# Two local attentions and two gated MLPs run as one block, linear attention divided anew over the engines, attention without its unread products

## The chip, the cores and the metric

The kernel runs on one core of a Trainium2 chip. Five engines work side by side: PE (TensorE) multiplies matrices, DVE (VectorE) and POOL (GpSimd) do elementwise work, ACT (ScalarE) does activations and copies, SP (SyncE) issues the DMAs. They wait for each other by semaphores. The time is the device time of one execution in microseconds, lower is better.

## The reference

A decoder of two layers on x of 32 sequences x 128 tokens x 128 features, float32. Each part is added to x, and the sum is normalized over the features:

```
x = norm(x + attention(x))            # 16 heads, one K and V for all of them
x = norm(x + cross_attention(x, ctx)) # 16 heads, causal
x = norm(x + local(x))                # two layers of: local attention, then gated MLP
x = norm(x + latent_attention(x))     # latent KV, rope, causal
x = norm(x + linear_attention(x, ctx))# relu features, k'v and q'(k'v) / q'sum(k')
x = norm(x + experts(x))              # 4 transformer layers, the best 2 per sequence weighted
```

The parts that the change touches, cut down (eight heads of 64 in the local attention, `shift_token` moves half of the features by one token):

```
h = shift_token(x); q, k, v = split(h @ wqkv)
q, k = rotary_xpos(l2norm(q) * qs, l2norm(k) * ks)
x = x + softmax(8 * q @ k.T + band) @ v @ wo
h = norm(shift_token(x)) * lg + lb
a, g = split(h @ w1 + b1)
x = x + (a * gelu(g)) @ w2 + b2
```

```
q, k, v = (norm(t @ w) * gamma + beta for t, w in ...)
q, k, v = relu(q) + 1e-6, (relu(k) + 1e-6) * mask, v * mask
kv = einsum('bhnd,bhne->bhde', k, v)
att = q @ kv / (q @ k.sum(1) + 1e-6)
out = norm(att @ dense_w + dense_b) * gamma + beta
```

## The kernel before

x lies in SBUF as `X` for the whole run, tokens in the partitions, B = 32 sequences side by side; a group is G = 4 sequences, there are NG = 8 groups. The program is a row of blocks. In a block every engine has its own instruction stream, and at the end of a block all engines meet before the next begins. Inside a block the order is written by hand as a software pipeline: `pipeline(eng, n, depth, step)` calls `step(k, p, on)` for k = 0 to n + depth - 2, `on[d]` says whether item k - d exists, and the middle steps are a loop on the engine. Waits name a semaphore and a count. `part.close()` raises the counts by what a part has used, so that the next part can count from 0.

**Attention** (class `Attention`, lines 549 to 777) is used six times: two in the first layer, four in the experts. Its stages follow each other by lags in items (sequences): scores at lag 3 (L599), logits at lag 5 (L615), the mix with V at lag 6 (L657), later the transposes and the output. Scores need operands stacked by DMA (L507, L508), three chunks of two sequences deep. While the pipeline fills (logits of an item exist, but the last stage has none yet, four steps) `keep_up` at L586 makes PE multiply six times into the logits' bank before it makes the logits. Nobody reads these products; the logits overwrite them.

**Local attention** (`local_attention`, L1063) and **gated MLP** (`gated_mlp`) are functions, called in turn for the two layers. The local attention has a block of presets (tables of cos and sin times the scales at L1081 to L1084, memsets) and a block with its pipeline of 32 items, depth 6 on DVE. POOL copies the input (L1100), PE turns it (L1174) and projects it (L1125), DVE divides (L1322) and adds the result to X (L1331). The MLP has a block with 8 groups: POOL copies (L1370), PE shifts (L1390), DVE copies back (L1432) and makes the statistics (L1009 to L1023), POOL the power (L1060), DVE normalizes (L1034), PE turns (L1406), ACT scales (L1423), PE makes both halves (L1399, L1401), ACT the Gelu (L1418), DVE gates (L1457), PE projects (L1382), DVE adds (L1449). The MLP's buffers share the arena with those of the local attention.

**Linear attention** (L1730) has a block of 8 groups. DVE makes q and k positive (L1858, L1859), POOL masks v and k (L1770, L1774), PE makes kv (L1823), DVE masks it (L1893), PE makes att (L1794), DVE divides and spreads it over a diagonal in four products, one for each sequence of the group (L1877), PE sums the spread (L1811) and projects it (L1802), DVE adds the bias (L1884), normalizes the output (L1009 to L1034) with a power from POOL (L1060), POOL scales by gamma (L1780), DVE adds beta (L1899) and adds to X (L1903).

## Time and profile before

| what | value |
| --- | --- |
| median of 3 runs | 3039.3 us (3034.78 to 3045.13) |
| the profiled execution | 3035.4 us |
| its span, first to last instruction | 3033.5 us |
| busy: PE, DVE, ACT, POOL | 2523.3, 2085.3, 1720.0, 1795.1 us |
| busy share: PE, DVE, ACT, POOL | 83, 69, 57, 59% |
| mean granted TensorE clock | 0.930 of 2.4 GHz |
| local attentions | 458 to 794 and 893 to 1230 us |
| gated MLPs | 794 to 893 and 1230 to 1330 us |
| linear attention | 1798 to 1933 us |

The profile is one execution, taken by the hardware profiler. Line numbers such as L1877 are those of the kernel before. In a row of the order of time the first number is the start in us from the span's start, the second the time that the group of equal instructions took; square brackets give the idle time of that engine just before, and who ended it. The granted clock is a share of 2.4 GHz; its other level is 1.2 GHz, shown as 0.50.

### The profile page before, as it was taken

How to read it: one execution, taken by the hardware profiler on the slowest of the kernel's cores; microseconds unless marked ns; L12 is line 12 of the kernel's file. 1: busy time of each engine (PE TensorE's matmuls, PEld its weight loads, DVE VectorE, ACT ScalarE, POOL GpSimd, SP SyncE). 2: the span in 40 equal slices, each digit the busy share in tenths (PEclk: the TensorE clock that was granted, in tenths of full speed). 3: DMA queues.
4: the chain of work that ended last, by engine and by line, in shares of the span. 5: the costliest groups of instructions: out<-in, count | busy, mean ns of one | idle time of the engine just before them, and what ended most of it. 6: DMA issues, size and time to landing. Idle time of an engine off the chain costs nothing. (4 is left out here: it accounts for less than half of the span.)

```text
span 3033.5 us, 70970 instructions
## 1 busy us (share of the span) xinstructions
PE 2523.3 (83%) x22064; PEld 1736.5 (57%) x22064; DVE 2085.3 (69%) x5153; ACT 1720.0 (57%) x3422; POOL 1795.1 (59%) x2157
## 2 busy tenths in 40 slices
PE   7879968999779999776999745589689988988983
PEld 4545645766546666543677543366456656655653
DVE  3764656777557777456777688677758767775876
ACT  4654566777427777321666550367357656745754
POOL 3744646666226666136988462276657657765764
PEclk9989989999999999998999868799899999999997
DMA  4221210000000000000000000022013102202201
GB/s 154 93 76 60 68 34 1 0 0 0 1 0 1 0 0 0 1 17 0 1 0 0 21 9 0 21 78 77 17 44 99 51 21 81 90 1 65 95 16 28
DMA packets 101695, 100.24 MB, mean 33 GB/s; under 512 B 10192, under 2 KB 98576, under 8 KB 100880
## 3 DMA queue, kind: packets, MB, share of 16 engines
q1 hardware_dynamic: 101520, 98.04, 9.9%
q8 instruction: 93, 1.52, 0.2%
q14 instruction: 82, 0.67, 0.1%
HBM read 17.06 MB, written 2.10 MB: 6 GB/s over the span
## 5 line engine op out<-in xcount | busy, mean ns | idle before, releaser
L722 DVE TENSOR_REDUCE small<-banks 128x8 f32<-128x1024 f32 x384 | 465.5, 1218 | 177.4 <-PE banks L599 175.6
L565 POOL CAST blocks<-stack 32x512 fp32r<-32x512 f32 x768 | 474.7, 618 | 92.1 <-PE banks L615 36.5
L677 ACT ACTIVATE ring<-banks 128x1024 f32<-128x1024 f32 x384 | 393.6, 1025 | 181.2 <-PE banks L615 174.3
L1060 POOL TENSOR_TENSOR small<-small,C 128x4 f32<-128x4 f32 (+1 forms) x128 | 156.5, 1223 | 403.0 <-DVE small L1023 398.9
L615 PE MATMUL banks<-blocks,stack 128*128 128x512 f32 x768 | 307.1, 478 | 23.1 <-ACT ring L677 11.8
L1236 ACT ACTIVATE arena<-banks,arena 128x128 f32<-128x128 f32 x512 | 192.3, 462 | 128.8 <-DVE arena L1313 128.8
L657 PE MATMUL banks<-ring 128*32 128x128 f32 x6144 | 212.5, 280 | 3.7 <-ACT ring L694 1.9
L1125 PE MATMUL banks<-W,arena 128*128 128x512 f32 x384 | 202.5, 611 | 2.6 <-ACT arena L1271 2.6
L657 PEld LDWEIGHTS banks<-ring 128*32 128x32 f32 x6144 | 160.1, 111 | 74.9 <-issue 44.6
L528 POOL TENSOR_TENSOR arena<-arena,ring 128x256 f32<-128x256 f32 x192 | 140.3, 736 | 92.3 <-PE banks L615 53.1
L1113 POOL TENSOR_TENSOR arena<-arena,C 128x16 f32<-128x16 f32 x64 | 186.0, 2907 | 12.8 <-DVE arena L1339 12.4
L615 PEld LDWEIGHTS banks<-blocks,stack 128*128 128x128 f32 x768 | 126.4, 196 | 75.4 <-ACT ring L677 65.2
L599 PE MATMUL banks<-stack 32*128 32x128 f32 x3072 | 131.7, 288 | 43.4 <-DMA stack<-arena 24.5
L1136 PEld LDWEIGHTS banks<-arena 128*128 128x128 f32 x1024 | 123.9, 191 | 70.0 <-ACT arena L1262 56.0
L1292 DVE TENSOR_TENSOR arena<-banks,arena 128x512 f32<-128x512 f32 x128 | 88.4, 691 | 105.1 <-ACT arena L1229 105.1
L599 PEld LDWEIGHTS banks<-stack 32*128 32x128 f32 x3072 | 104.7, 190 | 91.7 <-issue 48.1
L559 POOL TENSOR_TENSOR small<-small 128x16 f32<-128x16 f32 x192 | 45.8, 239 | 182.4 <-DVE small L732 182.3
L1136 PE MATMUL banks<-arena 128*128 128x65 f32 x1024 | 141.1, 281 | 11.2 <-ACT arena L1262 9.6
L939 DVE TENSOR_REDUCE mx<-banks 128x4 f32<-128x512 f32 x128 | 88.0, 688 | 79.2 <-PE banks L862 79.2
L1105 POOL TENSOR_TENSOR arena<-arena 128x512 f32<-128x512 f32 x64 | 83.4, 1304 | 98.8 <-DVE arena L1297 93.3
L862 PE MATMUL banks<-stack 128*128 128x512 f32 x384 | 135.9, 463 | 0.0
L2059 PE MATMUL banks<-W,arena 128*128 128x128 f32 x1024 | 129.7, 288 | 6.5 <-ACT arena L2086 6.5
(285 smaller groups left out, 6623.1 us busy)
## 6 DMA issues: line engine op xcount, KB each, us to landing
stack<-ring SPq DMA_DIRECT2D x384, 128.0 KB, 2.1
stack<-arena SPq DMA_DIRECT2D x192, 128.0 KB, 2.1
W<-experts SPq DMA_DIRECT2D x4, 1220.0 KB, 5.8
W<-weights SPq DMA_DIRECT2D x1, 4422.0 KB, 16.4
ring<-ctx_t SPq DMA_DIRECT2D x16, 256.0 KB, 2.8
blocks<-small SPq DMA_DIRECT2D x192, 16.0 KB
X<-x SPq DMA_DIRECT2D x4, 512.0 KB, 6.0
out<-X SPq DMA_DIRECT2D x8, 256.0 KB, 2.3
```

Of the source, the lines that this page charges most:

```text
L528: pool.tensor_tensor(part, part, m.SHI[:, t.slot, which], ALU.subtract).then_inc(s.lo_ready.sem, 1)
L565: pool.tensor_copy(m.QB[rows, t.par, :, j, :], m.Qd[rows, t.slot, :, t.half].bitcast(F32)).then_inc(s.blocked.sem, 1)
L599: last = pe.matmul(m.ps[j][:, r * S:(r + 1) * S], m.Qd[rows, t.slot, r, t.half], m.Kd[rows, t.slot, r, t.half], start=not causal, stop=Tru ...
L615: last = pe.matmul(m.ps[4 + a][:, :], m.Kd[:, t.slot, 2 * u + a, t.half], m.QB[:, t.par, 2 * u + a].rearrange("p j s -> p (j s)"), start=n ...
L657: last = pe.matmul(m.ps[6][32 * j:32 * j + 32, r * S:(r + 1) * S], m.VS[:, r * HU + j, :], m.PTS[:, (2 * t.at + r // 2) % 3, r % 2, j * S: ...
L677: act.activation(m.PTS[:, (2 * t.at + u) % 3], m.banks[:, 4:6, :], ACT.Exp, scale=scale).then_inc(s.exped.sem, 1)
L722: dve.tensor_reduce(m.mxs[:, t.par, 2 * u:2 * u + 2, :], m.banks[:, 2 * u:2 * u + 2, :].rearrange("p j (r s) -> p j r s", r=NU), AXX, ALU. ...
L1060: pool.tensor_tensor(m.rv[:, p, 0:n], m.ve[:, p, 0:n], m.c("minus_half")[:, 0:n], ALU.pow).then_inc(s.rstd.sem, 1)
L1113: pool.tensor_tensor(fields.RN[:, 1 - p, :], fields.SS.rearrange("p i h -> p (i h)"), m.c("minus_half")[:, 0:2 * LH], ALU.pow).then_inc(s. ...
L1125: pe.matmul(m.ps[bank][:, :], fields.HT[:, q, :], wqkv[:, at * LH * LD:(at + 1) * LH * LD], start=True, stop=True).then_inc(done.sem, 1)
L1136: last = pe.matmul(m.ps[7 if u == 0 else 2][:, c * (LD + 1):(c + 1) * (LD + 1)], fields.PT[:, u, c * S:(c + 1) * S], fields.V[:, q, 2 * c ...
L1236: last = act.activation(fields.PR[:, u, c * S:(c + 1) * S], m.ps[4 + u][:, c * S:(c + 1) * S], ACT.Exp, bias=fields.bias[:, u, c:c + 1], s ...
```

## The change

- The local attention and the gated MLP become classes with one method for each engine, and the four parts (attention, MLP, attention, MLP) run in one block, each engine going from one part to the next without meeting the others. Where a part needs results of the one before, it waits for counts of `added`. All tables are made in one block ahead of them. The MLP's buffers move out of the arena into `ring` and `XTA`.
- The MLP's first group is handed over to the attention's last steps: shift on PE and statistics on DVE in step B + 1, normalization on DVE in step B + 2, transposes on PE and scaling on ACT in step B + 3.
- Linear attention: the spread of each group's fourth sequence goes to POOL, which can't read the matmul banks, so ACT copies that sequence first (`AT`); the normalization of the output goes from DVE to ACT, its mean, and the addition of beta, to POOL. The pipeline is one step deeper, and the output's buffer `ON` is doubled.
- `Attention` loses `keep_up`.

```diff
 class Attention: tensor
-        FILLING = 6
-        def keep_up(n):
-            for _ in range(n):
-                pe.matmul(m.ps[4][:, :], m.causal_bf[:, :], bcast(m.ident_bf[:, :], 1, HU), start=True, stop=True,
-                          skip_group_check=True)
         def logits(t, u):
             pe.wait_ge(*s.exped(2 * t.b + u))
-            if filling:
-                keep_up(FILLING)
...
+class LocalAttention:
+    def hand_over(self, program, eng):
+        bases = self.s.mark()
+        self.close()
+        program(eng)
+        self.s.back_to(bases)
+    def gpsimd(self, pool):
+            if on[0]:
+                if isinstance(k, int) and self.previous is not None:
+                    pool.wait_ge(*s.added(1 - NG if k < 2 else 0))
+                if not isinstance(k, int) and self.previous is not None:
+                    pool.wait_ge(*s.added(0))
+    def tensor(self, pe):
+            if isinstance(k, int) and k == 2:
+                pe.wait_ge(*s.added(0))
...
+            if isinstance(k, int) and k == B + 1:
+                self.hand_over(self.following.first_shift, pe)
+            if isinstance(k, int) and k == B + 3:
+                self.hand_over(self.following.first_turn, pe)
+    def scalar(self, act):
+            if isinstance(k, int) and k == B + 3:
+                self.hand_over(self.following.first_turned, act)
+    def vector(self, dve):
+            if isinstance(k, int) and k == B + 1:
+                self.hand_over(self.following.first_stats, dve)
+            if isinstance(k, int) and k == B + 2:
+                self.hand_over(self.following.first_norm, dve)
...
+class GatedMlp:
+    def stats(self, dve, k, p):
+        dve.wait_ge(*s.x_shifted(k + 1))
+        dve.tensor_copy(f.XS[:, p, :, 64:D], m.ps[0][:, 0:G * 64].rearrange("p (j d) -> p j d", j=G)
+                        ).then_inc(s.shift_in.sem, 1)
+        dve.wait_ge(*s.shift_in(k + 1))
+        dve.wait_ge(*s.x_turned(k - 1))
+        ln_stats(dve, m, s, k, p, G, lambda j: f.XS[:, p, j, :], 1e-5)
+        x = m.X[:, dyn(k * G, G), :]
+        dve.tensor_tensor(x, x, bcast(m.w(f"f{self.d}_b2"), 1, G), ALU.add).then_inc(s.biased.sem, 1)
+    def gpsimd(self, pool):
+        def step(g, p, on):
+            pool.wait_ge(*s.xn_ready(g - 1))
+            pool.wait_ge(*s.added((g + 1) * G - B))
+            pool.tensor_copy(f.XS[:, p], m.X[:, dyn(g * G, G), :]).then_inc(s.xs_ready.sem, 1)
+            rstd_on(pool, m, s, g, p, G)
+        pipeline(pool, NG, 1, step)
+    def tensor(self, pe):
+            if on[0]:
+                self.shift(pe, k, p)
+            if isinstance(k, int) and k == 1:
+                pe.wait_ge(*s.added(0))
...
+        pipeline(pe, NG, 3, step, 1)
...
 def linear_attention: gpsimd
+                if on[1]:
+                    g, q = k - 1, 1 - p
+                    pool.wait_ge(*s.at_copied(g + 1))
+                    pool.wait_ge(*s.zm_ready(g + 1))
+                    pool.wait_ge(*s.at_turned(g - 1))
+                    pool.tensor_tensor(spread[q][:, :, G - 1],
+                                       bcast(f.AT.rearrange("p (h e) -> p e h", h=H), 3, HD),
+                                       bcast(f.ZM[:, G - 1], 1, HD), ALU.mult).then_inc(s.last_spread.sem, 1)
+                if on[4]:
+                    pool.wait_ge(*s.fin_norm(k - 3))
+                    pool.tensor_tensor(f.ON[:, p], f.ON[:, p], bcast(m.w("y_gamma"), 1, G),
+                                       ALU.mult).then_inc(s.fin_scaled.sem, 1)
+                    pool.wait_ge(*s.fin_scaled(k - 3))
+                    pool.tensor_tensor(f.ON[:, p], f.ON[:, p], bcast(m.w("y_beta"), 1, G),
+                                       ALU.add).then_inc(s.fin_based.sem, 1)
                 if on[3]:
-                    rstd_on(pool, m, s, g, 1 - p, G)
+                    ln_scales(pool, m, s, k - 3, 1 - p, G)
 def linear_attention: scalar
+                if on[1]:
+                    act.wait_ge(*s.z_added(k))
+                    act.wait_ge(*s.last_spread(k - 1))
+                    act.activation(f.AT[:, :], m.ps[4][:, (n2 - 1) * N:(n2 - 1) * N + D], ACT.Copy
+                                   ).then_inc(s.at_copied.sem, 1)
+                if on[3]:
+                    c = k - 3
+                    act.wait_ge(*s.added(c - 1))
+                    ln_finish(act, m, s, c, 1 - p, G, lambda j: f.O[:, j, :],
+                              lambda j: f.ON[:, 1 - p, j, :]).then_inc(s.fin_norm.sem, 1)
 def linear_attention: vector
-                    for j in range(G):
+                    for j in range(G - 1):
...
-                if on[3]:
-                    ln_apply(dve, m, s, c, q, G, lambda j: f.O[:, j, :],
-                             lambda j: f.ON[:, j, :]).then_inc(s.fin_norm.sem, 1)
-                    dve.wait_ge(*s.fin_scaled(c + 1))
-                    dve.tensor_tensor(f.ON[:, :, :], f.ON[:, :, :], bcast(m.w("y_beta"), 1, G),
-                                      ALU.add).then_inc(s.fin_based.sem, 1)
-                    dve.wait_ge(*s.fin_based(c + 1))
-                    x = m.X[:, dyn(c * G, G), :]
-                    dve.tensor_tensor(x, f.ON[:, :, :], x, ALU.add).then_inc(s.added.sem, 1)
-                    dve.wait_ge(*s.added(c + 1))
+                if on[4]:
+                    dve.wait_ge(*s.fin_based(k - 3))
+                    x = m.X[:, dyn((k - 4) * G, G), :]
+                    dve.tensor_tensor(x, f.ON[:, p], x, ALU.add).then_inc(s.added.sem, 1)
```

The instruction order on DVE where the first local attention ends and the MLP begins, before (L1322 divides, L1331 adds to X, L1432 is the MLP's shifted copy):

```order
L1322 TENSOR_TENSOR arena<-banks,rs 128x4x64
L1331 TENSOR_TENSOR X<-banks,X 128x128 x2
L1093 UNCONDITIONAL_BRANCH
L1427 UNCONDITIONAL_BRANCH
L1432 COPY arena<-banks 128x4x64
L1009 BN_STATS small<-arena 128x6 x4
L1013 TENSOR_TENSOR small<-small 128x4
L1014 TENSOR_TENSOR small<-small 128x4
L1015 SCALAR_TENSOR_TENSOR small<-small 128x4
```

The same place on DVE now (L1353 divides, L1362 adds to X, L1430 is the shifted copy, L1027 normalizes):

```order
L1353 TENSOR_TENSOR arena<-banks,rs 128x4x64
L1430 COPY ring<-banks 128x4x64
L1002 BN_STATS small<-ring 128x6 x4
L1006 TENSOR_TENSOR small<-small 128x4
L1007 TENSOR_TENSOR small<-small 128x4
L1008 SCALAR_TENSOR_TENSOR small<-small 128x4
L1013 SCALAR_TENSOR_TENSOR small<-small 128x4
L1016 SCALAR_TENSOR_TENSOR small<-small 128x4
L1436 TENSOR_TENSOR X<-X,W 128x512
L1362 TENSOR_TENSOR X<-banks,X 128x128
L1350 RECIPROCAL rs<-banks 128x4
L1353 TENSOR_TENSOR arena<-banks,rs 128x4x64
```

The copy, the statistics and the bias of the MLP's group 0 stand ahead of the attention's last three additions; the normalization follows after the last division, ahead of the last two.

The order on DVE in the loop of linear attention, before, from the masked products to the next group's first product (L1893 masks kv, L1034 normalizes, L1899 adds beta, L1903 adds to X, L1858 begins the next step):

```order
L1893 TENSOR_TENSOR ring<-banks,C 128x288 x2
L1030 SCALAR_TENSOR_TENSOR small<-small 128x4
L1034 TENSOR_SCALAR ring<-ring,small 128x128 x4
L1899 TENSOR_TENSOR ring<-ring,W 128x512
L1903 ISA
L1903 TENSOR_TENSOR X<-ring,X 128x512
L1904 REGISTER_ALU
L1858 ISA
L1858 TENSOR_SCALAR ring<-arena 128x512
```

The same stretch on DVE now (L2003 masks kv, L2008 adds to X, L1963 begins the next step):

```order
L2003 TENSOR_TENSOR ring<-banks,C 128x288 x2
L2008 ISA
L2008 TENSOR_TENSOR X<-ring,X 128x512
L1963 ISA
L1963 TENSOR_SCALAR ring<-arena 128x512
```

And POOL in that loop now (L1850 and L1854 mask v and k, L1862 is the spread, L1867 gamma, L1870 beta, L1053 the power, L1040 the mean):

```order
L1850 TENSOR_TENSOR ring<-arena,W 128x4x128
L1852 REGISTER_ALU
L1853 REGISTER_ALU
L1854 TENSOR_TENSOR ring<-ring 128x512
L1861 REGISTER_ALU
L1862 TENSOR_TENSOR arena<-ring 128x8x128
L1866 REGISTER_ALU
L1867 TENSOR_TENSOR ring<-ring,W 128x512
L1870 TENSOR_TENSOR ring<-ring,W 128x512
L1052 REGISTER_ALU
L1053 TENSOR_TENSOR small<-small,C 128x4
L1040 TENSOR_TENSOR small<-small 128x4
```

DVE keeps only the addition to X there; POOL has three more products and the mean in each step.

## Rows read from the trace of the kernel before

**Rows 1.** Busy time by stage: bounds, length, PE, PEld, DVE, ACT, POOL, clock, DMA

```profile
794.00:893.00 99.00, 79.50 (x336) 48.82 (x336) 54.28 (x161) 23.97 (x33) 16.08 (x16) 0.91 0.00 0
1798.00:1933.00 135.00, 64.36 (x352) 45.67 (x352) 103.75 (x234) 18.52 (x20) 38.13 (x40) 0.73 0.00 1
```

**Rows 2.** Order of time, end of the first local attention and begin of the MLP

```profile
783.93 1.11 PE L1219 MATMUL banks<-W,arena 128*128 128x128 f32 x8
...
788.64 0.18 DVE L1319 RECIPROCAL rs<-banks 128x4 f32<-128x4 f32 x1 [3.09 <-PE banks L1136]
...
793.88 0.29 DVE L1331 TENSOR_TENSOR X<-banks,X 128x128 f32<-128x128 f32 x1 [2.65 <-PE banks L1219]
...
800.29 1.11 DVE L1034 TENSOR_SCALAR arena<-arena,small 128x128 f32<-128x128 f32 x4
...
804.52 1.92 PE L1399 MATMUL banks<-arena,W 128*128 128x512 f32 x2
804.76 0.42 DVE L1432 COPY arena<-banks 128x256 f32<-128x256 f32 x1 [3.36 <-PE banks L1390]
```

**Rows 3.** Order of time, PE at the end of the first MLP

```profile
889.51 2.94 PE L1382 MATMUL banks<-W,arena 128*128 128x128 f32 x24 [0.89 <-DVE arena L1457]
...
894.91 0.33 PE L1174 MATMUL banks<-C,arena 128*128 128x128 f32 x1 [2.46 <-POOL arena L1100]
...
895.88 3.28 PE L1125 MATMUL banks<-W,arena 128*128 128x512 f32 x4 [0.64 <-ACT arena L1271]
```

**Rows 4.** Order of time, linear attention, two full steps and the end

```profile
1838.37 1.53 POOL L1770 TENSOR_TENSOR ring<-arena,W 128x512 f32 x1
...
1841.49 0.28 DVE L1866 TENSOR_SCALAR ring<-banks 128x32 f32<-128x32 f32 x2
1841.74 1.04 POOL L1774 TENSOR_TENSOR ring<-ring 128x512 f32<-128x512 f32 x1 [1.83 <-DVE ring L1859]
...
1843.45 4.62 DVE L1877 TENSOR_TENSOR arena<-banks,ring 128x1024 f32<-128x1024 f32 x4
...
1850.34 0.82 DVE L1893 TENSOR_TENSOR ring<-banks,C 128x288 f32<-128x288 f32 x2
...
1854.99 1.27 DVE L1903 TENSOR_TENSOR X<-ring,X 128x512 f32 x1 [0.17 <-DVE ring L1899]
...
1857.31 0.28 DVE L1866 TENSOR_SCALAR ring<-banks 128x32 f32<-128x32 f32 x2
...
1903.26 0.29 DVE L1866 TENSOR_SCALAR ring<-banks 128x32 f32<-128x32 f32 x2 [0.21 <-DVE X L1903]
...
1931.50 0.69 DVE L1903 TENSOR_TENSOR X<-ring,X 128x512 f32<-128x512 f32 x1
```

**Rows 5.** Order of time, an expert's attention while it fills

```profile
2250.84 2.77 PE L586 MATMUL banks<-ident_bf,causal_bf 128*128 128x512 bf16 x6
...
2253.04 1.41 PE L615 MATMUL banks<-blocks,stack 128*128 128x512 f32 x2
...
2257.52 1.45 PE L586 MATMUL banks<-ident_bf,causal_bf 128*128 128x512 bf16 x6 [0.35 <-ACT ring L677]
...
2258.62 0.82 PE L615 MATMUL banks<-blocks,stack 128*128 128x512 f32 x2
...
2260.56 0.73 PE L615 MATMUL banks<-blocks,stack 128*128 128x512 f32 x2
...
2268.11 0.60 SPq L508 DMA_DIRECT2D stack<-arena  x1
...
2271.88 0.67 PE L599 MATMUL banks<-stack 32*128 32x128 f32 x16
```

**Rows 6.** The page's DMA issues: count, size, median us from issue to landing

```profile
stack<-ring SPq DMA_DIRECT2D x384, 128.0 KB, 2.1
```

**Rows 7.** Busy time by stretch in the same fill, columns as in rows 1

```profile
2253.00:2255.00 2.00, 1.46 (x4) 0.65 (x2) 0.61 (x2) 0.51 (x1) 0.49 (x2) 0.52 0.47 154
2255.00:2257.00 2.00, 1.43 (x19) 0.96 (x19) 0.04 (x1) 1.17 (x2) 0.60 (x1) 1.00 0.56 182
```

More of the change, by code:

```diff
@@ new lines, in step @@
+                for i in range(4):
+                    last = pe.transpose(m.ps[3][:, i * S:(i + 1) * S], fields.ON[:, i * S:(i + 1) * S],
+                                        m.c("ident"))
+                last.then_inc(s.on_turned.sem, 1)
+            if on[2]:
+                pe.wait_ge(*s.q_ready(b + 1))
+                pe.wait_ge(*s.k_ready(b + 1))
+                pe.wait_ge(*s.pt_ready(2 * b))
+                pe.wait_ge(*s.exped(2 * b))
+                for w in range(2):
+                    pe.matmul(m.ps[4 + w][:, :], m.ident_bf[:, :], bcast(m.band_bf[:, :], 1, W),
+                              start=True, stop=False, skip_group_check=True)
+                for i in range(W):
+                    for w in range(2):
+                        rows = slice(64 * w, 64 * w + 64)
+                        last = pe.matmul(m.ps[4 + w][:, i * S:(i + 1) * S], fields.QT[rows, i, :],
+                                         fields.KT[rows, i, :], start=False, stop=i == W - 1,
+                                         skip_group_check=True)
+                last.then_inc(s.scored.sem, 1)
@@ new lines, in step @@
+            if on[3]:
+                pe.wait_ge(*s.pt_ready(2 * c + 2))
+                if on[2]:
+                    pe.wait_ge(*s.v_ready(b + 1))
+                pe.wait_ge(*s.divided(2 * c))
+                mix(q, 1)
+            if on[4]:
+                pe.wait_ge(*s.ot_ready(e + 1))
+                for i in range(4):
+                    last = pe.matmul(m.ps[3][:, 0:D], fields.OT[:, i * S:(i + 1) * S], wo[:, i * D:(i + 1) * D],
+                                     start=i == 0, stop=i == 3)
+                last.then_inc(s.projected.sem, 1)
@@ L2324, in program @@
     normalize(nc, m, s, keep_to=m.XR)
-    with nc.Block() as block:
-        @block.sync
-        def _(sp):
-            sp.wait_ge(rest_loaded, 16)
+    m.rest_loaded = rest_loaded
+    local_presets(nc, m, s)
+    parts = []
     for d in range(DEPTH):
-        local_attention(nc, m, s, d)
-        gated_mlp(nc, m, s, d)
+        parts += [LocalAttention(m, s, d, previous=parts[-1] if parts else None), GatedMlp(m, s, d)]
+        parts[-2].following = parts[-1]
+    run(nc, s, parts)
     with nc.Block() as block:
```

734 lines of the change are left out of this document (362 added, 372 removed).

## The prediction

> **What bounds the kernel now.** I read the page first (busy shares and their 40 slices), then the busy time by stage, then the order of time at the places that the change touches. The page's chain of waits says nothing here: it covers only the last normalization. No engine is full over the span (PE leads with 83%), so each stage has its own limit. The gated MLP is a chain of short steps: in its 99 us DVE is busy 54, ACT 24 and POOL 16 us, and the granted clock is 0.91 [rows 1]. Linear attention holds DVE 104 of 135 us, PE 64, POOL 38, ACT 19, at clock 0.73 [rows 1]: DVE sets its pace. In the first steps of an attention PE is the limit, and part of its work there is a product that nobody reads.
>
> **A. Local attention to gated MLP (twice).** Before, the MLP's first instructions wait for the end of the block. DVE adds the last sequence at 793.88 (to 794.17), the first group is normalized until 801.4, turned, and the first wide product runs at 804.52 [rows 2]. Now group 0 (sequences 0 to 3, added long before) is shifted and its statistics are made while the attention drains. PE's shift stands behind its product of 783.93, so at about 785.1; DVE's part (copy to bias, 796.1 to 798.8 before, 2.7 us) fits into the 3.09 us in which DVE waited before 788.64 [rows 2]. Queued behind it is the addition of sequence 29, which now comes at 788.5; PE's transposes for the next sequence wait for it, some 0.4 us. The normalization (1.3 us with its small operation) goes after the division and holds up the addition of sequence 30, for which PE waits: 1.0 us on the path, less the slack of the first delay. The last addition so ends at about 795.2 instead of 794.2. PE then turns group 0 (0.6 us, behind its last product), ACT scales it (0.8 us), and the first wide product starts at about 796.8 instead of 804.52: 7.7 us. The second group's shifted copy, at 804.76 before, comes at 796.1: 8.6 us. The MLP's chain goes by whichever of these ends last in its step; I take 8.0, so 16.0 for both. The MLP's table load on ACT (first Gelu) stays covered by the product it waits for. Bounds: 5.5 us each (if the shift had to wait until all that DVE has queued is through, 2.5 us more) to 9.5 (8.6 and 1 us less at the low clock).
>
> **B. MLP to the second local attention (once).** PE ends its last projection at 889.51 + 2.94 = 892.45; the second attention's first transpose ran at 894.91 and its first projection at 895.88 [rows 3]. Between them stood the last addition, the block's end, six table products and the copy of the input. The copy is now made early by POOL, so the transpose follows at 892.5: 2.4 us. Nothing that waits for the whole MLP (bank 7, POOL from its third step) is needed before that. Before the first attention six more table products (0.1 us apart) stand against one block less: 0. Bounds 1 to 3.
>
> **C. Linear attention.** A full step of DVE lasts 1857.31 - 1841.49 = 15.8 us [rows 4]. Gone from it: one of four spread products (4.62 / 4 = 1.15 us) and all between the end of the masked products, 1850.34 + 0.82 = 1851.16, and the addition at 1854.99, that is 3.83 us: the normalization (now ACT), both waits for POOL, and the addition of beta (now POOL) [rows 4]. Added: one small product, 0.1. That gives 10.9. The addition of 1854.99 took 1.27 us beside a POOL product, the one of 1931.50 alone 0.69 [rows 4]: POOL now has more to run beside DVE's SBUF products, for which I add 0.3: 11.2 us. Steps: from the third group's start on there are five full ones (before 15.5 on average), now one of 10.3 (nothing to add to X yet) and four of 11.2, 55.1 us instead of 77.3; the two steps before are shorter by one spread each, 2.2. So the last group's start, at 1903.26 before, comes 24.4 us earlier. The tail lasted 1931.50 + 0.69 - 1903.26 = 28.9 us. Now its last three groups go one behind another over POOL and ACT: power and mean 1.3, ACT 1.65 (four in the pace of 0.41), gamma and beta 2 x 1.26 and hand-overs, 5.5 us a group. The first of them can start 7.5 us after the last group's start, so 7.5 + 3 x 5.5 + 0.7 = 24.7 us, 4.2 less. C saves 28.6 us.
> POOL's own load in a step: 0.2 + 2 x 1.04 + the spread + 2 x 1.26 + 1.2 for power and mean. No row shows a POOL product of 1024 elements; twice the 512-element rows gives 2 x 1.04 to 2 x 1.53 (the highest in this stage); I take 2.4, so 8.4, and 9 with hand-overs, below 11.2. The spread hides beside DVE's own three (3.5 us). Bounds for C: 18 us (POOL or contention makes the step 13.3) to 36 (9.9, with PE at the full clock and no contention).
> The Trainium skill, "GPSIMD Engine Reference", section on performance pitfalls, says that GpSimd pays about half more per element where it reads SBUF with a step over 8 bytes; AT is read across heads, 8 floats apart. By it the spread would cost up to 3.6 us and POOL 10.2 in a step, still under 11.2: the sum stays. The trace has no such read in this stage.
>
> **D. Six attentions without the unread products.** Four steps of each lose six products. In the expert attention of 2245 they run from 2250.84; the logits wait behind them until 2253.04: 2.2 us at the low clock. The next six stand from 2257.52 on, the logits follow 1.1 us later, and PE has no gap in that step but 0.35 us [rows 5]. So at most 2.2 + 3 x 1.1 = 5.5 us. What is late next: the loads of sequences 6 and 7. They may start when the logits that end at 2260.56 + 0.73 = 2261.3 are done; POOL, ACT and SP then work in turn until the sixth load is issued at 2268.11 + 0.60, and it lands 2.1 us later [rows 5, 6]. So 9.5 us from logits to scores, where the PE took until 2271.88, 10.6 [rows 5]. With two unread batches less in those steps PE alone would need 8.4, and the load decides: 1.1 of the 2.2 us is kept. 2.2 + 1.1 + 1.1 = 4.4 us an attention; for the causal one, where PE sets the pace in all steps, 5.5. Together 5 x 4.4 + 5.5 = 27.5.
> Against it stands the clock. The products also kept PE busy: granted clock 0.52 in 2253 to 2255, 1.00 from 2255 on [rows 7]. Now PE pauses for the first exponential 2.2 us earlier, having been busy for less time, and a stretch at the low clock costs about 2 us of a fill step (its products, 3.75 us a step, take twice as long). I count half of the attentions with one such stretch, 0.9 us each: 5.5 us off. D saves 22. Bounds: 4 (the clock stays low for two steps everywhere) to 33 (nothing else late, all 5.5).
> The Trainium skill, "TensorE: Matmul & The Clock Gate", section "Why this matters for your kernels", advises to keep TensorE busy to get past the low clock, which speaks against taking filler out. By it every attention would pay and D come near its lower bound; it is rival 1.
>
> **The sum.** 16.0 + 2.4 + 28.6 + 22 = 69 us, from the profiled execution's 3035.4 (span 3033.5): 2966. The median of the runs shown is 3039.3, 0.13% above the profiled one; I put 1 us on for that and forecast 2967.
>
> **Rivals.**
> 1. The clock takes the gain of D. For it: the rows at 0.52 above; against: it rose in one step, and PE is near full without the filler. D gives 4: 2985.
> 2. POOL becomes the bound of linear attention: its step reaches 13.3 us. For: POOL goes from 5.4 to 9 us of work, and products slow each other (1.27 against 0.69). C gives 18: 2978.
> 3. The upper ends: more of PE's work at the full clock in MLP and linear attention, whose clocks are 0.91 and 0.73. A 19, C 34, D 27: 2954.
> 4. Slower: PE at half clock beyond the fill. An item's 3.75 us of products then cost 7.5, in a pace of 4.2: 3.3 us lost each. The gains without the clock, 74.5, are used up from 3.8 items per attention on; at five in each of six, 99 us are lost: 3060. Against: PE, then full without a pause, got its clock back within 5 us in every fill of this trace.
> 5. The hand-over brings nothing (A and B 0, waits for the previous part still order all) and D little: 3004.
>
> **How the numbers follow.** Forecast 0.56, rival 1 0.18, rival 2 0.12, rival 3 0.09, rival 4 0.03, rival 5 0.02. The forecast's own range is 2955 to 2979. The range for 8 in 10 reaches from rival 3 past rival 1: 2945 to 2994. All but rival 4 are faster by over 0.3% (9 us, about what can be told from no change); I leave 0.02 for a sum of small losses between: faster 0.95, same 0.02, slower 0.03.
>
> **What would show it.** A: DVE's shifted copy of group 0 before the last three additions, and the first wide product within 2.5 us of the last addition. B: no gap over 0.5 us on PE at the MLP's end. C: DVE steps of 11.2 us, POOL's spread 2.1 to 3.1 us, the stage at about 105 us instead of 134. D: the first logits 2.2 us earlier against the scores, scores of the seventh sequence 4.4 earlier, clock over 0.9 from the third step. I am wrong where a full step of linear attention is over 13 us, where the attentions' fills are no shorter, or where the MLP's first product still comes 10 us behind the last addition.

## The result, and the profile after

The changed kernel takes 2961.3 us (median of 4 runs, 2953.24 to 2964.5) against 3042.2 beside it: 0.9739 of before, 95% interval 0.9722 to 0.9756. The forecast was 2967. The profiled execution took 2964.3 us, its span of 2962.5 us is 71.0 shorter than before, and the steps of the forecast add up to 69. By the ratio the change is worth 79 us (74 to 85), so some 8 us lie between other executions than the two profiled ones, and the table can't place them. All times below are from such traces, one for each run; where a term is compared, the same two instructions were looked up in each.

| step | forecast | in the two traces |
| --- | --- | --- |
| A, attention to MLP, twice | 16.0 | 7.9 + 7.0 = 14.9 |
| B, MLP to second attention | 2.4 | 2.6 |
| C, linear attention | 28.6 | 132.9 - 103.7 = 29.2 |
| D, six attention fills | 22 | 246.3 - 221.2 = 25.1 |
| fill of the first local attention | - | 2.9 lost |

A is counted from the last input transpose of a local attention to the MLP's first wide product (44.45 us before in both), B from the MLP's last pair of wide products to the next attention's first input transpose, C from the first positive product to the last addition, D from an attention's first scores to its first addition: this stretch, in which the pipeline has not yet filled, is called a fill below. For the local attention the fill is the time from its first to its fifth input transpose.

Busy time by stage after, the first MLP and linear attention, columns as in [rows 1]:

```profile
793.50:882.00 88.50, 75.83 (x332) 46.84 (x331) 49.80 (x143) 23.95 (x33) 14.04 (x15) 0.96 0.00 0
1778.90:1882.70 103.80, 59.48 (x352) 41.84 (x352) 77.30 (x184) 33.10 (x60) 67.53 (x64) 0.76 0.01 1
```

DVE's work in linear attention fell from 104 to 77 us and POOL's rose from 38 to 68: DVE is still the busier one, by little. The order of time where the first local attention ends, after (L1362 adds to X, L1430 is the MLP's shifted copy, L1491 its first wide product):

```profile
783.95 0.42 DVE L1430 COPY ring<-banks 128x256 f32<-128x256 f32 x1 [0.16 <-PE banks L1410]
786.54 0.28 DVE L1362 TENSOR_TENSOR X<-banks,X 128x128 f32<-128x128 f32 x1
...
790.26 0.28 DVE L1362 TENSOR_TENSOR X<-banks,X 128x128 f32<-128x128 f32 x1
...
793.20 0.29 DVE L1362 TENSOR_TENSOR X<-banks,X 128x128 f32<-128x128 f32 x1 [2.66 <-PE banks L1243]
...
795.07 1.02 PE L1491 MATMUL banks<-arena,W 128*128 128x512 f32 x2
795.27 0.42 DVE L1430 COPY ring<-banks 128x256 f32<-128x256 f32 x1 [1.78 <-PE banks L1410]
```

Group 0's copy stands ahead of the last three additions, and the wide product follows 1.6 us behind the last one, 10.35 before [rows 2]. At the MLP's end PE goes on without a gap, where it had 2.46 us [rows 3]:

```profile
879.73 2.40 PE L1475 MATMUL banks<-W,ring 85*128 85x128 f32 x20
881.97 0.27 PE L1198 MATMUL banks<-C,arena 128*128 128x128 f32 x1
```

A full step of linear attention, 11.1 us between the first two rows of L1971 (10.75 between the next two) where [rows 4] has 15.8, and the last addition:

```profile
1832.79 0.29 DVE L1971 TENSOR_SCALAR ring<-banks 128x32 f32<-128x32 f32 x2 [0.74 <-PE banks L1887]
1833.06 1.03 POOL L1854 TENSOR_TENSOR ring<-ring 128x512 f32<-128x512 f32 x1
1833.79 0.85 DVE L1977 TENSOR_TENSOR ring<-ring,C 128x512 f32<-128x512 f32 x1
1834.76 3.48 DVE L1986 TENSOR_TENSOR arena<-banks,ring 128x1024 f32<-128x1024 f32 x3
1834.86 2.14 POOL L1862 TENSOR_TENSOR arena<-ring 128x1024 f32<-128x1024 f32 x1 [0.77 <-DVE ring L1977]
...
1843.92 0.29 DVE L1971 TENSOR_SCALAR ring<-banks 128x32 f32<-128x32 f32 x2 [1.17 <-PE banks L1887]
...
1854.67 0.29 DVE L1971 TENSOR_SCALAR ring<-banks 128x32 f32<-128x32 f32 x2 [1.80 <-PE banks L1887]
...
1881.97 0.69 DVE L2008 TENSOR_TENSOR X<-ring,X 128x512 f32<-128x512 f32 x1 [5.60 <-POOL ring L1870]
```

The expert attention of [rows 5], after (L594 scores, L608 logits):

```profile
2196.86 1.12 PE L594 MATMUL banks<-stack 32*128 32x128 f32 x16 [2.29 <-DVE small L715]
...
2198.30 1.20 PE L608 MATMUL banks<-blocks,stack 128*128 128x512 f32 x2
...
2206.03 1.19 PE L608 MATMUL banks<-blocks,stack 128*128 128x512 f32 x2
...
2215.42 0.53 PEld L594 LDWEIGHTS banks<-stack 32*128 32x128 f32 x16 [0.27 <-DMA stack<-arena]
```

The first logits stand 17.1 us behind the first scores (2181.24), before 19.4 (2253.04 - 2233.63), and the scores of the seventh sequence 34.2 instead of 38.25. But the clock is worse than in [rows 7]:

```profile
2196.00:2198.00 2.00, 1.12 (x16) 0.96 (x16) 1.25 (x2) 0.00 (x0) 1.92 (x4) 0.70 0.03 8
...
2204.00:2206.00 2.00, 2.00 (x33) 1.36 (x32) 1.48 (x3) 1.02 (x1) 1.24 (x2) 0.50 0.43 142
2206.00:2208.00 2.00, 1.82 (x22) 1.03 (x18) 0.13 (x1) 1.34 (x2) 0.70 (x2) 0.74 0.03 8
```

The granted clock is 1.2 GHz for some 10 us from PE's wait of 2.29 us on; before it was for 6.8.

### The profile page after: what moved, and what is told of

It reads as the page before. It is cut to its first block and busy times, and to the rows that moved or that the text cites. A ratio compares the mean times of both kernels' runs of the same rounds, so it can differ in the third digit from the quotient of the medians.

```text
span 2962.5 us, 70730 instructions
## 1 busy us (share of the span) xinstructions
PE 2487.6 (84%) x21920; PEld 1720.6 (58%) x21920; DVE 2058.6 (69%) x5105; ACT 1733.1 (59%) x3462; POOL 1822.9 (62%) x2178
## 5 line engine op out<-in xcount | busy, mean ns | idle before, releaser
L670 ACT ACTIVATE ring<-banks 128x1024 f32<-128x1024 f32 x384 | 393.2, 1024 | 146.7 <-PE banks L608 139.6
L1053 POOL TENSOR_TENSOR small<-small,C 128x4 f32<-128x4 f32 (+1 forms) x128 | 157.6, 1231 | 375.3 <-DVE small L1016 370.9
L608 PE MATMUL banks<-blocks,stack 128*128 128x512 f32 x768 | 310.4, 483 | 21.9 <-ACT ring L670 11.1
L594 PE MATMUL banks<-stack 32*128 32x128 f32 x3072 | 133.9, 292 | 44.0 <-DMA stack<-arena 26.6
L608 PEld LDWEIGHTS banks<-blocks,stack 128*128 128x128 f32 x768 | 126.8, 199 | 69.7 <-ACT ring L670 62.9
L594 PEld LDWEIGHTS banks<-stack 32*128 32x128 f32 x3072 | 106.6, 193 | 94.5 <-issue 46.1
L1125 POOL TENSOR_TENSOR arena<-arena 128x512 f32<-128x512 f32 x64 | 83.6, 1306 | 113.6 <-DVE arena L1328 105.3
L1129 POOL TENSOR_TENSOR arena<-arena 128x512 f32<-128x512 f32 x64 | 83.3, 1301 | 86.9 <-DVE arena L1328 86.9
```

The lines of the kernel that those rows point to most:

```text
L594: last = pe.matmul(m.ps[j][:, r * S:(r + 1) * S], m.Qd[rows, t.slot, r, t.half], m.Kd[rows, t.slot, r, t.half], start=not causal, stop=Tru ...
L608: last = pe.matmul(m.ps[4 + a][:, :], m.Kd[:, t.slot, 2 * u + a, t.half], m.QB[:, t.par, 2 * u + a].rearrange("p j s -> p (j s)"), start=n ...
L670: act.activation(m.PTS[:, (2 * t.at + u) % 3], m.banks[:, 4:6, :], ACT.Exp, scale=scale).then_inc(s.exped.sem, 1)
L1053: pool.tensor_tensor(m.rv[:, p, 0:n], m.ve[:, p, 0:n], m.c("minus_half")[:, 0:n], ALU.pow).then_inc(s.rstd.sem, 1)
```

## The experiments

Twelve runs follow, each beside the kernel before in the same group: ten new kernels, the changed kernel again, and one of the ten again. Ratios are to the kernel before.

**Parts alone.** `attention_alone` is before without the unread products:

```diff
-            if filling:
-                keep_up(FILLING)
```

> The kernel before, less the six unread products in four steps of each of the six attentions (part D alone). Prediction's step D: the products cost 5.5 us an attention, 4.4 are kept where the loads of the seventh sequence come late, and the clock takes some of it: 22 us, so about 3018. Rival 1 (the clock takes the gain): 4 us, so 3036. Nothing lost to the clock: 28 us, 3012. In the trace I expect the first expert attention 4.4 us shorter from its first scores to its last addition, as in the changed kernel (48.8 to 53.2 us ahead). If the 4.9 us that the changed kernel lost between the first and second attention (2.3) and in the fill of the first local attention (2.6) come from this edit, they are lost here as well; if they come from the new block of the local parts, this kernel keeps the second.

Measured: 3011.7 against 3038.7 us, ratio 0.9917 [0.9902, 0.9932], so 20.7 to 29.8 us. Rival 1 falls. The six fills take 221.7 us instead of 246.3. Over the seven traces without unread products and with none added the sum is 217.8 to 222.2, mean 220.3: D is 26 us. From the first to the last addition no difference goes with the edit (161 us in the second attention, 123 to 131 in the others, over all kernels). The fill of the first local attention took 32.6 us as in the changed kernel, 29.7 before, so the new block isn't what lengthens it; what does is taken up with the fillers. From the end of the first attention's last addition to the second's first scores it was 29.5 us, before 27.5; the changed kernel has 29.9 in one trace and 28.1 in another, so this doesn't come with the edit each time.

`linear_alone` is before with the changed linear attention (the diff ahead of the prediction, its last three functions).

> The kernel before with the linear attention of the changed one, and nothing else (part C alone). Prediction's step C: 28.6 us, so about 3011. If POOL or the shared use of SBUF were the bound (rival 2), 18 us: 3021. In the trace DVE's step at 11.2 us and the stage about 28 us shorter. As the start of the stage falls at another phase of the clock here, a difference of over 1 us from the 28.4 us of the changed kernel would say that the clock has a part in it.

Measured: 3009.5 us, ratio 0.9908 [0.9892, 0.9923], so 23 to 33 us. Its stage took 103.9 us, the changed kernel's 103.7, before 132.9: C is 29, at another place in time and with the same steps. Its six fills took 246.3 us as before.

`no_hand_over` takes the first group's hand-over out (cut down to DVE; PE and ACT alike):

```diff
-            if isinstance(k, int) and k == B + 1:
-                self.hand_over(self.following.first_stats, dve)
...
-        pipeline(dve, NG, 3, step, 1)
+        pipeline(dve, NG, 3, step)
```

> The changed kernel without the hand-over of the MLP's first group: the four local parts still run in one block, but group 0 is shifted, measured, normalized and turned only after the attention's last steps. Prediction's step A puts 16.0 us on the hand-over: slower than the changed kernel by 16 us (8 a pass), 0.9792 of before instead of 0.9739. Rival: the gain comes from leaving out the block's end and its presets, and the hand-over brings little: slower by 0 to 5 us. The passage from MLP to the second local attention (step B, 3.1 us measured) should stay as it is, since it needs only the common block. In the trace the first wide product 8 us later against the last addition than in the changed kernel.

Measured: 2974.7 us, ratio 0.9789 [0.9774, 0.9804], where the changed kernel has 0.9739 and, in another group, 0.9742: some 15 us, uncertain by 7 to 9. The trace is sharper. From the last input transpose to the first wide product it took 42.6 us both times, where before has 44.45 and the changed kernel 36.5 (37.5 in its second pass). So leaving the block's end and the presets out gives 1.9 us a pass, and the hand-over 6. B's stretch is 5.55 us with and without the hand-over, before 8.17: it needs only the common block. The last addition came 33.8 us behind the last input transpose here and 34.7 with the hand-over, 0.9 us where the forecast charged 1.0. The rows at the end of the first attention, `no_hand_over`:

```profile
790.04 0.29 DVE L1362 TENSOR_TENSOR X<-banks,X 128x128 f32<-128x128 f32 x1 [2.66 <-PE banks L1243]
790.48 0.42 DVE L1430 COPY ring<-banks 128x256 f32<-128x256 f32 x1
...
798.86 1.91 PE L1491 MATMUL banks<-arena,W 128*128 128x512 f32 x2
```

**Linear attention taken apart.** `spread_on_dve` puts the fourth spread back:

```diff
-                    for j in range(G - 1):
+                    for j in range(G):
...
-                    pool.tensor_tensor(spread[q][:, :, G - 1],
```

> The changed kernel with the spread of each group's fourth sequence back on DVE; ACT's copy and POOL's product for it are left out. The rest of linear attention stays as changed. Prediction's step C puts 1.15 us a step on this product, on the path because DVE sets the pace: eight groups, 8 to 9 us slower than the changed kernel. Rival: POOL or the waits for its spread already set the pace in places (PE's sum needs it), then it costs 3 to 5 us. In the trace DVE's full step at 12.2 instead of 11.1 us and the stage at 116 us instead of 107.

Measured: 0.9796 [0.9772, 0.982], 2974.2 us, and the stage 118.7 us, 15 more than in the changed kernel. Both theories were too low: the full step is 13.0 and not 12.2 us. The order of time in it (L1960 is DVE's product of two SBUF operands, L1858 and L1861 are gamma and beta):

```profile
1837.70 1.26 POOL L1858 TENSOR_TENSOR ring<-ring,W 128x512 f32<-128x512 f32 x1
1837.79 1.72 DVE L1960 TENSOR_TENSOR ring<-ring,C 128x512 f32<-128x512 f32 x1
1839.04 1.61 POOL L1861 TENSOR_TENSOR ring<-ring,W 128x512 f32<-128x512 f32 x1
```

Without the spread POOL starts gamma at once, and DVE's product, 0.69 us alone, takes 1.72: the 1.17 us that POOL's product has left, and then 0.55. `gamma_after_product` tries this directly:

```diff
                 if on[4]:
+                    if on[1]:
+                        pool.wait_ge(*s.zm_ready(k))
                     pool.wait_ge(*s.fin_norm(k - 3))
```

> spread_on_dve with one more wait on POOL: its product by gamma starts only when DVE's product of two SBUF operands (L1960 there, 0.69 us alone) is through. In spread_on_dve POOL's gamma product (1.26 us) began 0.2 us before DVE's, which then took 1.58 to 1.72 us: it ended 0.6 to 0.7 us after POOL's had ended. Theory 1 (such a DVE product stands still while a POOL product of SBUF operands runs): DVE's product takes 0.7 us, its full step 12.1 us instead of 13.0, and the stage is 5 to 6 us shorter. Theory 2 (the two only share bandwidth): the work is the same and only moved, DVE's spreads beside gamma and beta become longer in turn (4.62 us for four), no change. Theory 3 (POOL, begun later, becomes late for the next group): slower.

```profile
1822.44 0.69 DVE L1962 TENSOR_TENSOR ring<-ring,C 128x512 f32<-128x512 f32 x1
1823.17 4.62 DVE L1968 TENSOR_TENSOR arena<-banks,ring 128x1024 f32<-128x1024 f32 x4
1823.29 1.28 POOL L1860 TENSOR_TENSOR ring<-ring,W 128x512 f32<-128x512 f32 x1 [1.04 <-DVE ring L1962]
```

Theory 1 holds: DVE's product takes 0.69 us, the spreads beside gamma and beta stay at 4.62, and the full steps are 11.9 to 12.1 us. The stage is 115.3, 3.4 us shorter (5 to 6 expected; the two steps before the full ones became 0.4 us longer each). By ratio, 0.9782 [0.9758, 0.9807], the two can't be told apart. The Trainium skill, "SBUF — State Buffer", section "Who interferes with whom", says that a DVE instruction with two SBUF inputs contends with a GpSimd instruction that reads SBUF, and that the pair of ports they share is an exclusive lock. These rows agree: 1.72 us beside POOL's product, 0.69 with none beside it.

`two_on_pool` moves a second spread to POOL (ACT copies two sequences):

```diff
-                    for j in range(G - 1):
+                    for j in range(n2):
```

> The changed kernel with two spreads of each group on POOL (ACT copies both sequences, DVE keeps two). DVE's step loses one more product of 1.16 us: 10.0 us. POOL's rises by the 2.14 us that its spread took: 0.2 + 2 x 1.04 + 2 x 2.14 + 2 x 1.26 + 1.2 = 10.3, with hand-overs 11. Theory A (DVE sets the pace until POOL is full, as step C has it): POOL is now the bound or level with DVE, the full step stays at 10.5 to 11 us and the stage changes by less than 3 us either way. Theory B (the pace comes from the chain through ACT's copy, the spread and PE's sum, rival 2's mechanism): the step grows by 1 to 2 us and the stage by 8 to 16. Theory C (DVE alone counts): 8 us shorter.

Measured: 0.9773 [0.9749, 0.9797], stage 110.2 us, 6.5 longer than in the changed kernel; full steps 12.2 to 12.3. None of the three came true as sized. POOL's gamma and beta, pushed back by 2.14 us, now lie beside DVE's statistics, whose small products wait for them:

```profile
1815.03 1.27 POOL L1869 TENSOR_TENSOR ring<-ring,W 128x512 f32<-128x512 f32 x1
1815.09 1.23 DVE L1008 SCALAR_TENSOR_TENSOR small<-small 128x4 f32<-128x4 f32 x1
...
1816.38 1.26 POOL L1872 TENSOR_TENSOR ring<-ring,W 128x512 f32<-128x512 f32 x1
1816.43 1.23 DVE L1013 SCALAR_TENSOR_TENSOR small<-small 128x4 f32<-128x4 f32 x1
```

A product of 128x4 elements takes 1.23 us instead of 0.16, twice a step: 2.1 us, which is what lies between the 10.0 us forecast and the 12.2 measured. So of the three divisions tried (no, one and two spreads on POOL) the changed kernel's is the best, and its POOL products lie for the most part beside DVE's reads of the matmul banks.

**The clock.** `wait_filler` puts unread products where PE should be waiting anyway:

```diff
         def scores(t):
             pe.wait_ge(*self.stacked(t))
+            if isinstance(t.b, int) and t.b == 1:
+                keep_up(8)
...
+            if isinstance(t.b, int) and t.b == 0 and u == 1:
+                keep_up(4)
             pe.wait_ge(*s.exped(2 * t.b + u))
```

> The changed kernel with unread products put back where PE waits anyway: eight 128x512 bfloat16 products (0.24 us each at the full clock) ahead of the wait in which PE idles 2.3 us before the scores of the second sequence, four ahead of the wait of 1.1 us before the first sequence's second logits, all into a bank that nobody uses yet. In the changed kernel the clock falls in that first wait and stays at 1.2 GHz for about 10 us. Theory 1 (PE's idle time lets the clock fall, and the fill is then paced by PE): the clock stays at 1.00 over the fill and each attention gains 2 to 3 us, 12 to 18 us in all, 0.9687 of before. Theory 2 (in the fill the DMA chain from logits to the loads of the seventh sequence decides): under 1 us an attention, no difference. Theory 3 (unread products cost what they take wherever they stand): slower by up to 3 us an attention.

Measured: 2957.0 us, 0.973 [0.9714, 0.9745], no difference that can be told. I had the wrong wait: the 2.29 us stand ahead of the third sequence's scores (b = 2), and eight products ahead of the second's cost 1.7 us each time (second scores at 14.1 us instead of 12.4 behind the first). `filler_in_waits` mends this and adds fifteen products in the first local attention's fill:

```diff
-            if isinstance(t.b, int) and t.b == 1:
+            if isinstance(t.b, int) and t.b == 2:
...
+            if isinstance(k, int) and k == 2 and self.previous is None:
+                for _ in range(15):
+                    pe.matmul(m.ps[6][:, :], m.causal_bf[:, :], bcast(m.ident_bf[:, :], 1, 4), start=True, stop=True,
+                              skip_group_check=True)
             if on[2]:
                 pe.wait_ge(*s.k_norm(b + 1))
```

> The changed kernel with unread products (128x512 bfloat16, 0.24 us each at the full clock) in PE's waits, now in the right ones: eight ahead of the scores of each attention's third sequence (PE waits 2.29 us there), four ahead of the first sequence's second logits (wait 1.11 us), and fifteen in the fill of the first local attention, ahead of the transposes of K for the first sequence (wait 3.95 us). The kernel wait_filler had the eight one step too early, where they stood on the path: first scores to second scores rose by 1.7 us, yet from there to the first addition it took 19.4 to 21.6 us instead of 21.3 to 21.7. Theory 1 (these waits let the clock fall): each attention's fill 1.5 to 2 us shorter, the local attention's 2.9 us shorter (back at 29.7): 12 to 15 us, 0.9695 of before. Theory 2 (the loads decide): 0 to 0.5 us an attention, the local attention alone gains: 0.973. Theory 3 (unread products cost time even there): slower than the changed kernel by 1 us an attention.

Beside it ran the changed kernel itself, unchanged:

> The changed kernel once more, unchanged, so that the other kernels of this group have it beside them: 0.974 of before. Its trace tells which differences between two traces come back with the program and which don't. I expect the fill of the first local attention (input transposes of its first sequence to that of its fifth) at 32.6 us again, as in four traces of kernels without the unread products (29.7 in the trace of before), and the passage from the first scores to the first addition at 34 us in the third and fourth expert attention.

Measured: 2936.9 us, 0.9673 [0.9649, 0.9697], against 2960.4 us, 0.9742 [0.9717, 0.9767]. So a version that beats both kernels; as the intervals are wide, it ran again:

> filler_in_waits once more, unchanged. By its first group it beats the changed kernel by 23.5 us (ratios 0.9673 and 0.9742 of before); filler_linear, with the same fillers in the attentions, came out at 0.9702 with attentions 5 to 9 us longer in its trace, so a part of the 23.5 is chance: clock drops in the steady state that fall differently from run to run. What comes back with the program should be the fills: 33, 42.4, 37 and three times 32 us from first scores to first addition, where the changed kernel has 34, 46, 38 to 39 and three times 34 (together 11 us), and the local fill at 29.8. I expect 0.969 of before, 2947.

Measured: 2940.6 us, 0.9684 [0.967, 0.9697]. It comes back. Over the six fills the granted clock is at 1.2 GHz for 7 and 18 us in its two traces, in the changed kernel's two for 69 and 61. In the fill of an expert attention PE now has 2.4 GHz where it had 1.2 (`filler_again`; L586 are the unread products, in the wait behind the second scores):

```profile
2176.17 0.67 PE L601 MATMUL banks<-stack 32*128 32x128 f32 x16 [0.77 <-ACT arena L437]
...
2176.93 1.89 PE L586 MATMUL banks<-ident_bf,causal_bf 128*128 128x512 bf16 x8
...
2180.80 0.69 PE L617 MATMUL banks<-blocks,stack 128*128 128x512 f32 x2
```

```profile
2178.00:2180.00 2.00, 1.49 (x20) 0.72 (x18) 1.77 (x3) 0.00 (x0) 1.86 (x4) 1.00 0.03 8
2180.00:2182.00 2.00, 1.30 (x7) 0.68 (x7) 1.98 (x2) 0.51 (x2) 1.81 (x4) 1.00 0.00 0
```

The six fills took 208.8 and 215.1 us in its two traces (expected 11 us less than 221, got 6 to 12), and the first local fill 29.75 us in every kernel with the fillers. Of the 17 to 23 us these account for 9 to 15 against the changed kernel's first trace, for 4 to 10 against its second; the rest lies in clock drops elsewhere (the second MLP, first wide to last projecting product, took 85.4 us instead of 88.3 and 88.0, but `spread_on_dve`, without fillers, has 85.4 too), and why those fell better isn't settled.

The expectation on the local fill in `after_again` missed: 29.8 us, not 32.6. So one program takes both times, and the granted clock tells them apart. In the seven traces with 32.6 us it rises to 2.4 GHz some 5 us behind the first input transpose and falls again at some 11 us for about 7 us; in `before` and `after_again` it rises only at some 10 us and stays up. These seven are out of eight traces of kernels that have neither the old unread products nor fillers there. With the fillers it rose early and didn't fall, in four traces of four. The traces with the old products have 29.7 and 31.4 us; whether taking those out makes the fall likelier isn't shown by so few.

`filler_linear` adds twelve such products a step in linear attention, and `masks_earlier` also moves V's masking on POOL ahead of the power and the mean:

```diff
+                    for _ in range(12):
+                        pe.matmul(m.ps[7][:, :], m.causal_bf[:, :], bcast(m.ident_bf[:, :], 1, 4), start=True,
+                                  stop=True, skip_group_check=True)
                     pe.wait_ge(*s.q_ready(g + 1))
```

> filler_in_waits (23.5 us faster than the changed kernel by the medians of their group) with twelve more unread products a step in linear attention, ahead of PE's wait for the masked k'v, where PE idles 3.2 to 4.1 us; after it its eight products took 1.4 to 1.5 us at the low clock (1.15 at the full), and DVE waits 0.5 to 1.2 us a step for them. Theory 1 (the low clock lengthens DVE's step through this wait): DVE's full step 10.9 -> 10.4 us, the granted clock of the stage 0.80 -> 1.0, 3 to 5 us in all over eight groups and the tail, 0.966 of before. Theory 2 (DVE waits for the round trip by semaphores, the clock matters little): no change. Theory 3 (PE comes late to its products because of the filler): slower by 1 us a step, 8 us.

> filler_linear with another order on POOL in linear attention: the copy of the mask and V's masking for the next group (0.38 + 1.22 us) go ahead of the power and the mean, into POOL's wait of 1.1 us, so that K's masking follows DVE's two positive products at once. In filler_linear K's masking (1.03 us from 1817.58) lay in the way of DVE's product of two SBUF operands, which took 1.31 to 1.36 us instead of 0.69: DVE had come earlier (clock 1.0 on PE, DVE's wait 0.22 instead of 0.5 us), and lost what it had won. Theory 1 (a DVE product of two SBUF operands stands still until POOL's product ends): DVE's product takes 0.69 to 0.8 us, its full step 9.8 instead of 10.3 to 10.5 us, the stage 3 to 4 us shorter. Theory 2 (POOL's power, now up to 0.5 us later, delays ACT's normalization and the addition): the step stays at 10.3 or grows.

Measured: 0.9702 [0.9675, 0.9728] and 0.97 [0.9687, 0.9714]; the stages 104.2 and 104.1 us, as long as without. In `filler_linear` PE's product took 1.22 us, and DVE's wait for it fell to 0.2 us, but in four of its eight steps its next product of two SBUF operands then ran into POOL's masking:

```profile
1827.41 0.29 DVE L1987 TENSOR_SCALAR ring<-banks 128x32 f32<-128x32 f32 x2 [0.23 <-PE banks L1903]
...
1828.18 1.03 POOL L1867 TENSOR_TENSOR ring<-ring 128x512 f32<-128x512 f32 x1
...
1828.40 1.36 DVE L1993 TENSOR_TENSOR ring<-ring,C 128x512 f32<-128x512 f32 x1
```

In `masks_earlier` that product takes 0.69 us as theory 1 had it, but V's masking now lies beside the statistics:

```profile
1817.91 1.05 POOL L1884 TENSOR_TENSOR ring<-arena,W 128x512 f32<-128x512 f32 x1
1818.11 0.87 DVE L1015 TENSOR_TENSOR small<-small 128x4 f32<-128x4 f32 x1
```

The gain of 0.7 us is given back in part there: its full steps are 10.6 us, not 9.8. But the meeting of DVE and POOL is not all. From the first group's denominators (L1987) to the last group's, `filler_linear` is 1.5 us shorter than the changed kernel (66.0 for 67.5), and `masks_earlier` 1.8. Both lose over 2 us ahead of that, in the first group. PE's wait there is 1.0 us in the changed kernel, and the twelve products take 4.5, ahead of work that is ready from 1778.0 on (`filler_linear`):

```profile
1776.95 4.49 PE L1896 MATMUL banks<-ident_bf,causal_bf 128*128 128x512 bf16 x12
...
1781.27 1.15 PE L1903 MATMUL banks<-ring 128*128 128x144 f32 x8
...
1782.45 0.29 DVE L1987 TENSOR_SCALAR ring<-banks 128x32 f32<-128x32 f32 x2 [3.43 <-PE banks L1903]
```

DVE waits 3.43 us there, in the changed kernel 1.39. That is theory 3 for one group and theory 1, smaller than forecast, for the others; the same fillers from the second group on have not been tried.

## Why the prediction was right

**A**, 16.0: right, with 14.9 in this trace, 13.3 in the changed kernel's other one (`after_again`), and 15.8 in six traces of kernels with the same local parts, where the clock holds in both passes. The mechanism is as forecast, and the delay of the last addition is 0.9 us where 1.0 was charged. What the forecast gave to the hand-over as a whole is for a quarter the missing block end (3.7 us of 15.8).

**B**, 2.4: 2.6.

**C**, 28.6: 29.2, but by two errors that cancel, so that the closeness is luck. The five full steps took 9.8 and then 10.5, 10.7, 11.1 and 10.8 us (forecast 10.3 and four of 11.2, with 0.3 for contention that doesn't show), the first two are 3.1 us shorter instead of 2.2, and 0.7 us are won ahead of them. So the last group's start comes 28.2 us earlier, not 24.4. The tail is 28.0 us and not 24.7 (before 28.9). The step that failed is "5.5 us a group": I had power and mean, ACT, gamma and beta in a row. In the trace the next group's bias (L1994) and statistics wait for ACT instead (one buffer, `O`, for them), and in them L1006 waits for POOL's addition of beta (L1870): 0.97 us instead of 0.17:

```profile
1865.72 0.69 DVE L1994 TENSOR_TENSOR ring<-banks,W 128x512 f32<-128x512 f32 x1 [3.00 <-ACT ring L1046]
1867.04 1.26 POOL L1870 TENSOR_TENSOR ring<-ring,W 128x512 f32<-128x512 f32 x1
1867.35 0.97 DVE L1006 TENSOR_TENSOR small<-small 128x4 f32<-128x4 f32 x1
1869.02 1.40 POOL L1053 TENSOR_TENSOR small<-small,C 128x4 f32<-128x4 f32 x1 [0.72 <-DVE small L1016]
1870.79 1.65 ACT L1046 ACTIVATE ring<-ring,small 128x128 f32<-128x128 f32 x4 [1.19 <-POOL small L1040]
1872.54 0.69 DVE L1994 TENSOR_TENSOR ring<-banks,W 128x512 f32<-128x512 f32 x1 [3.00 <-ACT ring L1046]
```

The chain is then power and mean 1.6, ACT 1.65, bias 0.69, statistics 2.5, with hand-overs 6.8 us a group. With the 7.5 us until it begins, two such groups, 6.1 for the last one and 0.7 for its addition to X it gives 27.9 of the 28.0. No run with a second buffer was made, so this cause is read from the trace alone.

The spread took 2.14 us where I took 2.4. That is 2.06 times the 1.04 of a 512-element product. The half more that the Trainium skill, "GPSIMD Engine Reference", section "Performance pitfalls for Q7 kernels", gives for reads with a long step isn't seen here. But the page speaks of the inner step, and in this read the innermost axis repeats one element; the long step lies in the next axis. So the run doesn't test the rule as it is worded.

**D**, 22: 25.1 here, 26 over seven traces. Rival 1 would have left 4. The fillers give a price for the clock: they took 44 to 62 us at 1.2 GHz out of the six fills and made them 4 to 12 us shorter, some 0.1 to 0.2 us for each us. Taking the old products out added 16 to 27 us at 1.2 GHz, which by that price cost 2 to 5 us, an estimate. So the 5.5 us for the clock were about right or a little high, and the 27.5 without it low by up to 4.

"The load decides" did not hold as forecast. In the changed kernel PE waits 1.2 to 1.5 us for a load before the seventh scores in three of six attentions, and in none before, but each time only as the first addition is made, so the fill as counted doesn't contain it. Only with the fillers do such waits stand inside the fill: 0.6 to 2.0 us before the fifth scores, in five of six fills of `filler_again`. The expectation of a clock over 0.9 from the third step was wrong: 1.2 GHz lasts 10 us instead of 6.8. Rival 4 did not come: between the first and the last addition of the six attentions the clock is at 1.2 GHz for 21 us in all, before for 30.

Of the advice of the Trainium skill, "TensorE: Matmul & The Clock Gate", section "Why this matters for your kernels", to keep TensorE busy: rival 1, which followed it, left D 4 us where 26 were measured, yet the kernels with the same kind of products in waits are 17 to 23 us faster than the changed one.

The rest of the sum: 2.9 us were lost in the first local fill, which the forecast didn't have. That D brought 3 us more than its 22 makes up for it in the total, which is luck too.

## What to carry to other kernels

Work whose only use is to keep the matmul engine busy belongs ahead of a wait, into a bank nobody reads, and shorter than the wait; ahead of work that is ready it costs time: 1.7 us for eight products one step too early, 2.0 us for twelve in linear attention's first group. Check the first steps of a pipeline by themselves, since a wait of the steady state may not exist there. When elementwise work is moved to GpSimd, draw up what VectorE does at that moment: beside its reads of the matmul banks it was free here (1.16 us a spread with and without), beside its products of two SBUF operands one of the two stood still. And when several chains feed a pipeline's tail, count the ones that a single buffer ties together, not only the moved instructions.

## What the runs showed of the hardware that I had not expected

- A VectorE product of 128x4 elements takes 1.23 us instead of 0.16 while a GpSimd product of 1.27 us runs, and the spreads that read a matmul bank take 1.16 us each with and without one beside them.
- The granted clock takes one of two courses in the same program: in the changed kernel the first local fill is 32.6 us in one trace (up early, down again for 7 us) and 29.8 in the other (up late, no fall).
- A GpSimd product of 1024 elements that reads one operand across heads (32 bytes apart, each repeated eight times) costs 2.14 us, hardly more per element than one of 512 at 1.04.
